# Attention and feed-forward block on eight cores: five query columns, with the first half of the queries, begin among the own tiles, and their loads alternate with the tiles'

## The chip, the cores and the metric

The program runs on all 8 NeuronCores of one Trainium2 chip, the same program on each with its own data. The time is the device time in microseconds (us) of the slowest core. Engines are named as in the profile: PE is TensorE, DVE is VectorE, ACT is ScalarE, POOL is GpSimd, SP is SyncE. DMAs here are issued by SP and by POOL; each of the two has a queue of its own that feeds the same 16 DMA engines.

## What is computed

`x` has 8192 rows of 4096 numbers. Cut to what matters:

```python
h = layernorm(x)
q = (h @ wq)            # 4096 x 4096: 32 heads of 128
k, v = h @ wk, h @ wv   # 4096 x 128: one head of keys and values for all
x = x + softmax(causal(q k^T / sqrt(128))) v @ wo
x = x + layernorm(x) @ W_base.T + b_base + lora(layernorm(x))   # top 2 of 8 experts
```

The change touches only the stage ahead of the attention: the layer norm of the core's own rows, the query projection, and the keys and values of the first half of the sequence.

## The kernel before

Each core owns 1024 rows of `x` (8 tiles of 128 rows, 2 MB each in f32) and computes their queries, and by itself the keys and values of the whole sequence, 16 groups of 512 rows. Eight of these groups (`NEARLY`) are done in the stage of this case, the other eight during attention. The stage has these parts.

**Own tiles.** SP loads tile `tt` into a staging buffer `xst` inside `qr` (L1281, buffers 0 to 3 in turn; a buffer is free again when ACT has normalised its tile, `a_ap`). DVE takes its statistics (`own_stats`, L898 to L903), ACT computes the scale and writes the normalised tile in bf16 to `xnb` (`own_norm`, L719 to L730, one instruction of 128x4096), PE transposes it in four quarters of 8 transposes (`own_quarter`, L441), and the quarters are copied into `xnT` by ACT (quarters 0 and 2, L736) and by DVE (1 and 3, L909). An engine runs its instructions in program order, so a copy written behind the statistics of a later tile waits for that tile's load too.

**Query columns.** `wq` is cut into 32 columns of 128 (one head each). POOL loads one as f32 and the DMA writes it as bf16 (1 MB; `load_wq`, L1205) into one of two buffers. A column is used twice, for rows 0 to 511 and for rows 512 to 1023 of the core: these halves are `HALVES`, numbered `hid` 0 to 63, each 32 matmuls of 128x512 (`query_chunks`, L533) into one of two banks, and one cast by ACT into `qr` (`copy_query`, L742). The first half of a column needs tiles 0 to 3 and the second all eight. Here hids 0 and 1 are columns 0 and 1 with rows 0 to 511, their matmuls placed four at a time behind the transposes of tiles 4 to 7. POOL loads column `ot + 2` when column `ot` is done with (`p_q`).

**Keys and values.** 32 quarters of the early groups are spread over the halves by the table `EARLY_QUARTER`: behind half `hid` PE does quarter `j` (`early_quarter`, 32 matmuls, L510 and L512). POOL loads the block `xe` of a quarter (`load_early`, L1216) into one of two buffers, when PE, ACT and DVE have done with quarter `j - 2`. ACT squares the block in eight pieces (L752) and DVE adds squares and values up (L924 to L933), eight sums a quarter with each waiting for ACT. After the fourth quarter PE forms means over partitions (`mean`, `mean_square`, L483 and L493), placed behind the next half, and waits there for the last sum. Then DVE and ACT finish the group (L944 to L970), and DVE begins the next group's sums behind that. POOL's loads of columns and of blocks stand in one program order, by `hid`.

The stage's end is the cast of hid 63; the attention begins behind it. The later stages are not touched.

Of the kernel before, what the change touches and what calls it, by code (L numbers as in the profile page):

```python
# [8 lines left out]
F32 = mybir.dt.float32  # L9
BF16 = mybir.dt.bfloat16  # L10
AF = mybir.ActivationFunctionType
# [207 lines left out]
def build_nc():  # L219
# [25 lines left out]
    with held:  # L245
# [137 lines left out]
        with semstack:  # L383
            c_setup, g_const = sem("c_setup"), sem("g_const")
            c_xo = [sem(f"c_xo{i}") for i in range(4)]
# [4 lines left out]
            c_wq = [sem(f"c_wq{i}") for i in range(2)]  # L390
# [38 lines left out]
            def pe(t):  # L429
# [3 lines left out]
                def own_quarter(n):  # L433
                    tt, q = n // 4, n % 4
                    if q == 0:
                        t.wait_ge(a_ap, tt + 1)
# [83 lines left out]
                def query_chunks(hid, c0, c1):  # L520
                    ot, hh = HALVES[hid]
                    if c0 == 0:
                        t.wait_ge(c_wq[ot % 2], 16 * (ot // 2 + 1))
# [3 lines left out]
                        if hid == 2:  # L527
                            t.wait_ge(a_te, 16)
                            t.wait_ge(d_te, 16)
                        if hid >= 2:  # L530
                            t.wait_ge(a_q, hid - 1)
                    for c in range(c0, c1):
                        ins = t.matmul(qps[hid % 2], wq[ot % 2][:, c * 128:(c + 1) * 128],  # L533
                                       xnT[:, c * 1024 + hh * 512:c * 1024 + (hh + 1) * 512],
                                       start=(c == 0), stop=(c == NCHUNK - 1))
# [178 lines left out]
            def act(s):  # L714
                after_setup(s)

                def own_norm(tt):
# [58 lines left out]
                for tt in range(8):  # L776
                    if tt + 1 < 8:
# [3 lines left out]
                    if tt >= 6:  # L781
                        copy_query(tt - 6)
                for hid in range(2, 64):
# [106 lines left out]
            def dve(v):  # L890
                after_setup(v)

                def own_stats(tt):
                    v.wait_ge(c_xo[tt % 4], 16 * (tt // 4 + 1))
                    if tt >= 1:
                        v.wait_ge(d_ag, tt)
                    for c in range(8):
                        ins = v.bn_stats(stats[:, c * 6:(c + 1) * 6], xst[tt % 4][:, c * 512:(c + 1) * 512])  # L898
# [76 lines left out]
                for tt in range(8):  # L975
                    if tt + 2 < 8:
# [3 lines left out]
                for hid in range(2, 64):  # L980
# [210 lines left out]
            def pool(g):  # L1191
# [10 lines left out]
                def load_wq(ot):  # L1202
                    if ot >= 2:
                        g.wait_ge(p_q, LAST_HALF[ot - 2] + 1)
                    g.dma_start(wq[ot % 2][:], wqh[ot]).then_inc(c_wq[ot % 2], 16)  # L1205
# [40 lines left out]
                for hid in range(2, 64):  # L1246
# [151 lines left out]
```

## Time and profile before

| | |
|---|---|
| three runs | 2851.62, 2852.61 (median), 3235.5 us |
| the profiled execution | 2854.69 us; span of its slowest core (core 6) 2853.0 |
| spans of the eight cores | 2835.5 to 2853.0 us |
| mean granted clock | 0.986 to 0.992 |
| busy in the span | PE 2699.7 us (95%), DVE 1545.3 (54%), ACT 1428.1 (50%), POOL 126.5 |
| DMA | 280 MB moved, 98 GB/s over the span |

The profile is of one execution, on core 6. Times of rows are us from the start of the span. PE's matmuls are pipelined, so the time of one (about 0.38 us) is longer than the distance to the next (0.216 us for 512 columns at full clock). The clock is given as a share of 2.4 GHz; 0.50 is 1.2 GHz. Of a DMA the profile has the time from issue to landing.

### The profile page before, as it was taken

Reading aid. Unit: us, or ns where it says so; the run is one execution under the profiler, and the core shown is the slowest. Engines: PE = TensorE matmul, PEld = TensorE weight load, DVE = VectorE, ACT = ScalarE, POOL = GpSimd, SP = SyncE. Lnnn points to the kernel's source line nnn. Section 1 sums busy time; section 2 is a strip of 40 time slices with the busy share of each in tenths; the row PEclk is TensorE's granted clock in tenths of the full one; section 3 lists DMA queues with packets and bytes.
Section 4 is the critical chain, followed back from the end, with each engine's and each line's share of the span. In section 5 each row is a group of like instructions: output and inputs, shape, how many; then the busy total and the mean of one; then the engine's idle time right before and its main releaser. Section 6 shows DMA issues by size and latency. Waiting matters only on the chain.

```text
span 2853.0 us, 42118 instructions; the slowest of 8 cores (2835.5 to 2853.0 us)
## 1 busy us (share of the span) xinstructions
PE 2699.7 (95%) x13151; PEld 1202.8 (42%) x13151; DVE 1545.3 (54%) x2212; ACT 1428.1 (50%) x1578; POOL 126.5 (4%) x245
## 2 busy tenths in 40 slices
PE   3999999997899999999999999998999998999999
PEld 2444444442333433434343434333444454544444
DVE  6676667757787777676767676641221232312121
ACT  5443333435798998989899999940000022100000
POOL 0000000000000000000000001000010000011000
PEclk8999999999999999999999999999999999999999
DMA  9977766656030303030211201639678769388932
GB/s 266 148 115 126 123 110 122 115 95 104 1 60 1 60 1 60 1 60 16 45 30 31 45 1 16 104 60 187 156 160 161 165 172 221 109 156 178 183 95 69
DMA packets 77029, 280.04 MB, mean 98 GB/s; under 512 B 8720, under 2 KB 9104, under 8 KB 62864
## 3 DMA queue, kind: packets, MB, share of 16 engines
q0 software_dynamic: 33616, 176.24, 36.8%
q1 hardware_dynamic: 38592, 84.33, 10.3%
q10 hardware_dynamic: 4608, 16.78, 2.0%
q8 instruction: 115, 1.88, 0.3%
q14 instruction: 98, 0.80, 0.1%
HBM read 417.89 MB, written 33.55 MB: 158 GB/s over the span
## 4 chain that ended last, share of the span: by engine, by line
PE 77%; DMA 9%; DVE 5%; ACT 4%; issue 4%; DVEq 0%; ACTq 0%; SPq 0%; POOL 0%; PEldq 0%; POOLq 0%
PE big L703 25%; PE bank L634 13%; PE big L533 13%; PE big L620 13%; DMA xres<-xown 5%; ACT uring L812 3%; PE bank L579 2%; DMA qr<-xown 2%; PE bank L588 2%; PE big L510 2%; PE big L512 2%; DMA wq<-wqh 1%; PE big L642 1%; DVE kwork L1006 1%; PE bank L461 1%
## 5 line engine op out<-in xcount | busy, mean ns | idle before, releaser
L812 ACT ACTIVATE uring<-big,shift 128x1024 bf16<-128x1024 f32 (+1 forms) x1056 | 1092.0, 1115 | 82.4 <-PE big L620 65.7
L620 PE MATMUL big<-qr,KV 128*128 128x512 bf16 x2080 | 632.7, 381 | 45.3 <-ACT uring L812 37.9
L703 PE MATMUL big<-xnT,qr 128*128 128x512 bf16 x2816 | 620.8, 381 | 8.3 <-DVE xsum L1177 8.3
L634 PE MATMUL bank<-uring,KV 128*128 128x512 bf16 x2080 | 607.0, 382 | 19.7 <-DVE praw L1046 18.8
L533 PE MATMUL big<-xnT,wq 128*128 128x512 bf16 x2048 | 456.1, 381 | 11.6 <-DVE xnT L909 6.6
L703 PEld LDWEIGHTS big<-xnT,qr 128*128 128x128 bf16 x2816 | 275.3, 98 | 340.1 <-issue 15.3
L1177 DVE TENSOR_TENSOR xsum<-big,xres 128x512 f32<-128x512 f32 x128 | 88.5, 691 | 540.5 <-DMA xres<-xown 223.5
L620 PEld LDWEIGHTS big<-qr,KV 128*128 128x128 bf16 x2080 | 187.9, 98 | 349.4 <-issue 175.1
L634 PEld LDWEIGHTS bank<-uring,KV 128*128 128x128 bf16 x2080 | 202.1, 98 | 275.2 <-issue 40.2
L533 PEld LDWEIGHTS big<-xnT,wq 128*128 128x128 bf16 x2048 | 199.9, 98 | 253.2 <-issue 21.0
L1006 DVE TENSOR_TENSOR kwork<-kwork,uring 128x2048 bf16<-128x2048 bf16 x204 | 249.6, 1224 | 81.8 <-ACT uring L812 79.6
L703 PE MATMUL big<-KV,qr 128*128 128x512 bf16 x1280 | 282.4, 381 | 0.0
L1006 DVE TENSOR_TENSOR kwork<-uring 128x2048 bf16<-128x2048 bf16 x144 | 176.2, 1224 | 126.6 <-ACT uring L812 125.4
L933 DVE TENSOR_TENSOR masks<-masks,kwork 128x512 f32<-128x512 f32 x240 | 166.3, 693 | 110.4 <-ACT kwork L752 110.4
L844 ACT ACTIVATE lnvn<-mvn,epst 128x1 f32<-128x1 f32 x8 | 2.4, 296 | 384.5 <-DVE negmu L1188 384.0
L703 PEld LDWEIGHTS big<-KV,qr 128*128 128x128 bf16 x1280 | 125.6, 98 | 151.2 <-issue 2.5
L752 ACT ACTIVATE kwork<-qr 128x512 f32<-128x512 bf16 x128 | 80.6, 629 | 132.6 <-DVE masks L933 93.8
L752 ACT ACTIVATE kwork<-xe 128x512 f32<-128x512 bf16 x128 | 80.7, 630 | 100.7 <-DVE masks L933 100.7
L1023 DVE TENSOR_TENSOR kwork<-kwork 128x1024 bf16<-128x1024 bf16 x144 | 99.7, 692 | 32.4 <-DVE kwork L1006 22.3
L588 PE MATMUL bank<-xnT 128*128 128x512 bf16 x256 | 97.0, 379 | 0.0
L579 PE MATMUL bank<-xnT 128*128 128x512 bf16 x256 | 97.0, 379 | 0.0
L742 ACT CAST qr<-big 128x512 bf16<-128x512 f32 x64 | 37.0, 578 | 101.7 <-PE big L533 101.7
(139 smaller groups left out, 1816.7 us busy)
## 6 DMA issues: line engine op xcount, KB each, us to landing
wq<-wqh POOLq DMA_DIRECT2D x32, 1024.0 KB, 11.8
xnT<-xt POOLq DMA_DIRECT2D x32, 1024.0 KB, 8.9
xnT<-woh POOLq DMA_DIRECT2D x48, 512.0 KB, 24.0
xnT<-wbh POOLq DMA_DIRECT2D x40, 512.0 KB, 26.3
qr<-xown SPq DMA_DIRECT2D x8, 2048.0 KB, 23.0
qr<-xt POOLq DMA_DIRECT2D x16, 1024.0 KB, 9.9
xe<-xt POOLq DMA_DIRECT2D x16, 1024.0 KB, 10.6
xres<-xown SPq DMA_DIRECT2D x64, 256.0 KB, 9.2
```

What stands on the lines that cost most here:

```text
L533: ins = t.matmul(qps[hid % 2], wq[ot % 2][:, c * 128:(c + 1) * 128], xnT[:, c * 1024 + hh * 512:c * 1024 + (hh + 1) * 512], start=(c == 0) ...
L579: ins = t.matmul(kvb, wkv_late(c, 0), xl[jq % NL][:, (c % 8) * 512:(c % 8 + 1) * 512], start=(c == 0), stop=(c == NCHUNK - 1))
L588: ins = t.matmul(kvb, wkv_late(c, 1), xl[jq % NL][:, (c % 8) * 512:(c % 8 + 1) * 512], start=(c == 0), stop=(c == NCHUNK - 1))
L620: ins = t.matmul(to, key_tile(j), qr[:, 4096 + e * 512:4096 + (e + 1) * 512], start=True, stop=not masks)
L634: ins = t.matmul(ppv, value_tile(j), u_t(b, 1, i), start=(j == 0), stop=(j == e))
L703: ins = t.matmul(yps[n % NB], raw3[:, tt, c * 128:(c + 1) * 128], ws[s % 3][:, c * 512:(c + 1) * 512], start=(c == 0), stop=(c == 31 and s ...
L752: s.activation(sqf, xe[j % 2][:, r * 512:(r + 1) * 512], AF.Square, bias=0.0, scale=1.0).then_inc(a_sqf, 1)
L812: s.activation(u_t(b, len(tiles)), big[BUF["scores", b]][:, 0:n], AF.Exp, bias=shift[:], scale=SCALE).then_inc(a_exp, 1)
L933: v.tensor_tensor(kC if last else accs, accs, sqf, OP.add).then_inc(d_as, 1)
L1006: v.tensor_tensor(tsum, x, u_t(first + 2 * i, 4), OP.add).then_inc(d_red, 1)
L1023: v.tensor_tensor(half, x[:, 0:1024], x[:, 1024:2048], OP.add).then_inc(d_t, 1)
L1177: v.tensor_tensor(xsum[n % 2][:], yps[n % NB], xres[n % 2][:], OP.add).then_inc(d_y, 1)
```

## The change

Five things, all in this stage. The order of `HALVES` begins with columns 0 to 4 with rows 0 to 511 (hids 0 to 4), then the same columns with rows 512 to 1023 (hids 5 to 9), then both halves of each further column. Hids 0 to 4 are written right behind tile 3, as 160 single matmuls, with the quarters of tiles 4 to 7 placed behind fixed numbers of them (`QUARTER_AFTER`). Columns 2 to 4 get places of their own, in the parts of `KV` and `qr` that are free at that time. The loads: column 0 is issued when tile 2 has landed; each next column when the one ahead has landed; tile 4 waits for column 0 (and for the norm of tile 2), tile 5 for column 1, tile 6 for column 2 and tile 7 for column 3; own tiles 4, 6 and 5, 7 go to buffers 2 and 3, as queries of rows 0 to 511 are written over buffers 0 and 1. `EARLY_QUARTER` starts at hid 9 and places a quarter every 13/8 halves, in place of hid 2 and every 29/16. ACT normalises a tile in four instructions of 128x1024, and PE can transpose a quarter behind each.

```diff
-HALVES = [(0, 0), (1, 0), (0, 1), (1, 1)] + [(ot, hh) for ot in range(2, 32) for hh in range(2)]
+NFIRST = 5
+HALVES = ([(ot, hh) for hh in range(2) for ot in range(NFIRST)]
+          + [(ot, hh) for ot in range(NFIRST, 32) for hh in range(2)])
 LAST_HALF = {ot: i for i, (ot, hh) in enumerate(HALVES)}
-EARLY_QUARTER = {2 + (29 * j) // 16: j for j in range(4 * NEARLY)}
+EARLY_QUARTER = {9 + (13 * j) // 8: j for j in range(4 * NEARLY)}
+def wq_place(ot):
+    return ot if ot < NFIRST else (ot - NFIRST) % 2
+def wq_before(ot):
+    return ot - NFIRST if ot < NFIRST + 2 else ot - 2
+LOAD_AFTER = {LAST_HALF[wq_before(ot)]: ot for ot in range(NFIRST, 32)}
+FIRST_CHUNKS = [(hid, c) for hid in range(NFIRST) for c in range(NCHUNK)]
+QUARTER_AFTER = ([64 + 8 * q for q in range(4)] + [96 + 8 * q for q in range(4)]
+                 + [128 + 6 * q for q in range(4)] + [160] * 4)
...
-        xst = [qr[:, 4096 + i * 8192:12288 + i * 8192].bitcast(F32) for i in range(4)]
+        xst = [qr[:, 4096 + i * 8192:12288 + i * 8192].bitcast(F32) for i in (0, 1, 2, 3, 2, 3, 2, 3)]
...
-        xe = [qr[:, 0:4096], xe1[:]]
+        xe = [xe1[:], qr[:, 0:4096]]
+        wqs = [wq[0][:], wq[1][:], KV[:, 0:4096], KV[:, 8192:12288], qr[:, 0:4096]]
...
-                for n in range(32):
+                for n in range(16):
                     own_quarter(n)
-                    if n >= 16:
-                        query_chunks(n // 8 - 2, 4 * (n % 8), 4 * (n % 8) + 4)
-                for hid in range(2, 64):
+                n = 16
+                for i, (hid, c) in enumerate(FIRST_CHUNKS):
+                    query_chunks(hid, c, c + 1)
+                    while n < 32 and QUARTER_AFTER[n - 16] == i + 1:
+                        own_quarter(n)
+                        n += 1
+                for hid in range(NFIRST, 64):
                     query_chunks(hid, 0, NCHUNK)
...
-                    s.activation(xnb[tt % 2], xst[tt % 4], AF.Identity,
-                                 bias=negmuro[:, tt:tt + 1], scale=rstdo[:, tt:tt + 1]).then_inc(a_ap, 1)
+                    for q in range(4):
+                        s.activation(xnb[tt % 2][:, q * 1024:(q + 1) * 1024],
+                                     xst[tt][:, q * 1024:(q + 1) * 1024], AF.Identity,
+                                     bias=negmuro[:, tt:tt + 1], scale=rstdo[:, tt:tt + 1]).then_inc(a_ap, 1)
...
-                g.wait_ge(c_xo[3], 16)
+                g.wait_ge(c_xo[2], 16)
                 load_wq(0)
-                g.wait_ge(c_xo[1], 32)
-                load_wq(1)
-                g.wait_ge(c_xo[3], 32)
+                for ot in range(1, NFIRST):
+                    g.wait_ge(c_wq[ot - 1], 16)
+                    load_wq(ot)
+                g.wait_ge(c_xo[7], 16)
                 load_kv_weights()
+                g.wait_ge(p_tx, 32)
                 load_early(0)
-                g.wait_ge(p_tx, 32)
-                load_early(1)
-                for hid in range(2, 64):
-                    ot = HALVES[hid][0]
-                    if hid == LAST_HALF[ot] and ot + 2 < 32:
-                        load_wq(ot + 2)
+                for hid in range(NFIRST, 64):
+                    if hid in LOAD_AFTER:
+                        load_wq(LOAD_AFTER[hid])
+                    if hid == LAST_HALF[NFIRST - 1]:
+                        g.wait_ge(p_q, hid + 1)
+                        load_early(1)
...
                 for tt in range(8):
                     if tt >= 4:
-                        s.wait_ge(a_ap, tt - 3)
-                    s.dma_start(xst[tt % 4], xown[tt * 128:(tt + 1) * 128, :]).then_inc(c_xo[tt % 4], 16)
+                        s.wait_ge(a_ap, 4 * (tt - 1))
+                        s.wait_ge(c_wq[tt - 4], 16)
+                    s.dma_start(xst[tt], xown[tt * 128:(tt + 1) * 128, :]).then_inc(c_xo[tt], 16)
```

Two places, as the built programs have them (`[waits sem_...]` are the semaphores that an instruction waits for; `x7` counts equal rows). First DVE, from behind its copies of tile 1 on: `BN_STATS` rows are a tile's statistics, and `sem_c_xo` with a number is the landing of a tile (before, number 0 here is tile 4 and number 1 is tile 5). Before:

```order
L898 BN_STATS stats<-qr 128x6 [waits sem_c_xo0,sem_d_ag]
L898 BN_STATS stats<-qr 128x6 x7
L901 BN_AGGR mvo<-stats 128x2 [waits sem_d_st]
L903 TENSOR_SCALAR negmuo<-mvo 128x1 [waits sem_d_ag]
L909 COPY xnT<-big 128x8x128 [waits sem_p_tx]
L909 COPY xnT<-bank 128x8x128 [waits sem_p_tx]
L898 BN_STATS stats<-qr 128x6 [waits sem_c_xo1,sem_d_ag]
L898 BN_STATS stats<-qr 128x6 x7
L901 BN_AGGR mvo<-stats 128x2 [waits sem_d_st]
L903 TENSOR_SCALAR negmuo<-mvo 128x1 [waits sem_d_ag]
L909 COPY xnT<-big 128x8x128 [waits sem_p_tx]
L909 COPY xnT<-bank 128x8x128 [waits sem_p_tx]
```

The statistics of tiles 4 and 5 stand ahead of the copies of tiles 2 and 3. With the change:

```order
L951 COPY xnT<-big 128x8x128 [waits sem_p_tx]
L951 COPY xnT<-bank 128x8x128 [waits sem_p_tx]
L940 BN_STATS stats<-qr 128x6 [waits sem_c_xo4,sem_d_ag]
L940 BN_STATS stats<-qr 128x6 x7
L943 BN_AGGR mvo<-stats 128x2 [waits sem_d_st]
L945 TENSOR_SCALAR negmuo<-mvo 128x1 [waits sem_d_ag]
L951 COPY xnT<-big 128x8x128 [waits sem_p_tx]
L951 COPY xnT<-bank 128x8x128 [waits sem_p_tx]
L940 BN_STATS stats<-qr 128x6 [waits sem_c_xo5,sem_d_ag]
L940 BN_STATS stats<-qr 128x6 x7
```

The copies of tile 2 now stand ahead of the statistics of tile 4, and those of tile 3 (the second pair of copies) behind tile 4 and ahead of tile 5. Now POOL at the start, the DMAs that it issues; `wq`, `KV` and `qr` fed from `wqh` are query columns, `KV<-wkvh` is the key and value weights, and the loads from `xt` are blocks of the early groups. Before:

```order
L1205 DMA wq<-wqh 128x4096 [waits sem_c_xo3]
L1205 DMA wq<-wqh 128x4096 [waits sem_c_xo1]
L1199 DMA KV<-wkvh 128x4096 [waits sem_c_xo3]
L1199 DMA KV<-wkvh 128x4096
L1216 DMA qr<-xt 128x4096
L1216 DMA xe<-xt 128x4096 [waits sem_p_tx]
L1205 DMA wq<-wqh 128x4096 [waits sem_p_q]
L1216 DMA qr<-xt 128x4096 [waits sem_p_eq,sem_a_sqf,sem_d_ax]
L1205 DMA wq<-wqh 128x4096 [waits sem_p_q]
```

With the change:

```order
L1249 DMA wq<-wqh 128x4096 [waits sem_c_xo2]
L1249 DMA wq<-wqh 128x4096 [waits sem_c_wq0]
L1249 DMA KV<-wqh 128x4096 [waits sem_c_wq1]
L1249 DMA KV<-wqh 128x4096 [waits sem_c_wq2]
L1249 DMA qr<-wqh 128x4096 [waits sem_c_wq3]
L1243 DMA KV<-wkvh 128x4096 [waits sem_c_xo7]
L1243 DMA KV<-wkvh 128x4096
L1260 DMA xe<-xt 128x4096 [waits sem_p_tx]
L1249 DMA wq<-wqh 128x4096 [waits sem_p_q] x2
L1260 DMA qr<-xt 128x4096 [waits sem_p_q]
L1260 DMA xe<-xt 128x4096 [waits sem_p_eq,sem_a_sqf,sem_d_ax]
```

Two columns that waited for own tiles have become five, of which four wait for the column ahead; the weights of keys and values and the first block stand behind all of them.

## Rows read from the trace of the kernel before

**Rows 1.** Stretches: length, busy us of PE, PEld, DVE, ACT, POOL (instructions), clock, DMA share, GB/s.
```profile
24.00:59.20 35.20, 14.15 (x136) 12.63 (x137) 27.29 (x51) 27.79 (x29) 1.20 (x2) 0.77 1.00 288
59.20:88.80 29.60, 23.35 (x184) 13.44 (x185) 15.99 (x28) 20.88 (x19) 2.09 (x4) 0.93 0.83 163
88.80:651.60 562.80, 557.86 (x2624) 253.82 (x2624) 366.14 (x568) 210.94 (x351) 32.03 (x61) 1.00 0.69 117
```

**Rows 2.** Waits of PE from 88 to 652 us: in total, times, longest.
```profile
PE big L533 <- DMA wq<-wqh: 4.9, 2, 3.6
```

**Rows 3.** Timeline at the start: start us, us, engine, line, operation [idle before, releaser].
```profile
26.69 4.85 DVE L898 BATCH_NORM_STATS2 stats<-qr 128x6 f32<-128x512 f32 x8 [1.53 <-DMA qr<-xown]
...
52.26 4.84 DVE L898 BATCH_NORM_STATS2 stats<-qr 128x6 f32<-128x512 f32 x8 [5.21 <-DMA qr<-xown]
...
62.07 4.84 DVE L898 BATCH_NORM_STATS2 stats<-qr 128x6 f32<-128x512 f32 x8 [2.99 <-DMA qr<-xown]
...
71.57 4.85 DVE L898 BATCH_NORM_STATS2 stats<-qr 128x6 f32<-128x512 f32 x8 [2.69 <-DMA qr<-xown]
...
59.23 1.87 PE L533 MATMUL big<-xnT,wq 128*128 128x512 bf16 x4 [6.45 <-DVE xnT L909]
...
33.68 0.67 POOL L1205 DMA_DIRECT2D wq<-wqh  x1 [32.21 <-DMA qr<-xown]
```

**Rows 4.** Chain of waits: start, us, what (a transposed quarter; one query half).
```profile
84.68 0.45 PE big L441 x8
...
100.92 6.91 PE big L533 x32
```

**Rows 5.** DMA queues to 260 us: packets, MB, share of time; column landings, 96 to 652.
```profile
q0 software_dynamic: 3608, 26.31, 62.9%
q1 hardware_dynamic: 1296, 16.81, 20.4%
...
DMA to landing us min/median/max: 8.6/11.5/16.5
```

**Rows 6.** Timeline of the last own tile, ACT and PE.
```profile
78.37 3.80 ACT L730 ACTIVATE xe<-qr,negmuro,rstdo 128x4096 bf16<-128x4096 f32 x1
82.08 0.99 ACT L736 COPY xnT<-big 128x1024 bf16<-128x1024 bf16 x1
...
83.87 0.60 ACT L742 CAST qr<-big 128x512 bf16<-128x512 f32 x1
...
88.80 7.07 PE L533 MATMUL big<-xnT,wq 128*128 128x512 bf16 x32 [0.19 <-DVE xnT L909]
```

**Rows 7.** Late columns: PE's timeline, a stretch's clock, POOL's issue and its landing.
```profile
254.58 7.07 PE L533 MATMUL big<-xnT,wq 128*128 128x512 bf16 x32 [1.29 <-DMA wq<-wqh]
403.86 8.75 PE L533 MATMUL big<-xnT,wq 128*128 128x512 bf16 x32 [3.65 <-DMA wq<-wqh]
...
406.00:410.00 4.00, 4.00 (x15) 1.61 (x14) 1.35 (x3) 0.18 (x1) 0.00 (x0) 0.73 0.93 137
...
237.88 0.54 POOL L1205 DMA_DIRECT2D wq<-wqh  x1
...
wq<-wqh POOLq DMA_DIRECT2D x1, 1024.0 KB, 16.5
```

**Rows 8.** Two means on PE, sums on DVE, landings of blocks `xe` in 96 to 652.
```profile
152.56 1.02 PE L483 MATMUL bank<-kwork,selsb 128*128 128x512 f32 x2
216.66 1.02 PE L483 MATMUL bank<-kwork,selsb 128*128 128x512 f32 x2
...
161.83 0.42 DVE L924 CAST kwork<-qr 128x512 f32<-128x512 bf16 x1
...
211.01 0.69 DVE L933 TENSOR_TENSOR masks<-masks,kwork 128x512 f32<-128x512 f32 x1 [0.29 <-ACT kwork L752]
...
212.60 0.69 DVE L933 TENSOR_TENSOR kwork<-masks,kwork 128x512 f32<-128x512 f32 x1 [0.29 <-ACT kwork L752]
...
DMA to landing us min/median/max: 8.8/10.5/11.7
```

More of the change, by code:

```diff
@@ L384, in build_nc @@
             c_setup, g_const = sem("c_setup"), sem("g_const")
-            c_xo = [sem(f"c_xo{i}") for i in range(4)]
+            c_xo = [sem(f"c_xo{i}") for i in range(8)]
             d_st, d_ag, d_nm, d_te = (sem(n) for n in ("d_st", "d_ag", "d_nm", "d_te"))
@@ L389, in build_nc @@
             c_wkv, c_wkvl, p_S, a_S = sem("c_wkv"), sem("c_wkvl"), sem("p_S"), sem("a_S")
-            c_wq = [sem(f"c_wq{i}") for i in range(2)]
+            c_wq = [sem(f"c_wq{i}") for i in range(NFIRST)]
             p_q, a_q = sem("p_q"), sem("a_q")
@@ L434, in own_quarter @@
                     tt, q = n // 4, n % 4
-                    if q == 0:
-                        t.wait_ge(a_ap, tt + 1)
+                    t.wait_ge(a_ap, n + 1)
                     if n >= 4:
@@ L521, in query_chunks @@
                     ot, hh = HALVES[hid]
+                    w = wqs[wq_place(ot)]
                     if c0 == 0:
-                        t.wait_ge(c_wq[ot % 2], 16 * (ot // 2 + 1))
+                        t.wait_ge(c_wq[wq_place(ot)], 16 * (1 + (ot >= NFIRST) * ((ot - NFIRST) // 2 + 1)))
                         if hid == 0:
@@ L526, in query_chunks @@
                             t.wait_ge(d_te, 8)
-                        if hid == 2:
+                        if hid == NFIRST:
                             t.wait_ge(a_te, 16)
@@ L532, in query_chunks @@
                     for c in range(c0, c1):
-                        ins = t.matmul(qps[hid % 2], wq[ot % 2][:, c * 128:(c + 1) * 128],
+                        ins = t.matmul(qps[hid % 2], w[:, c * 128:(c + 1) * 128],
                                        xnT[:, c * 1024 + hh * 512:c * 1024 + (hh + 1) * 512],
@@ L775, in act @@
                 own_norm(0)
-                for tt in range(8):
-                    if tt + 1 < 8:
+                for tt in range(4):
+                    if tt + 1 < 4:
                         own_norm(tt + 1)
@@ L780, in act @@
                     own_copy(4 * tt + 2)
-                    if tt >= 6:
-                        copy_query(tt - 6)
-                for hid in range(2, 64):
+                own_norm(4)
+                copy_query(0)
+                own_norm(5)
+                copy_query(1)
+                own_copy(16)
+                own_copy(18)
+                own_norm(6)
+                copy_query(2)
+                own_copy(20)
+                own_copy(22)
+                own_norm(7)
+                copy_query(3)
+                own_copy(24)
+                own_copy(26)
+                copy_query(4)
+                own_copy(28)
+                own_copy(30)
+                for hid in range(NFIRST, 64):
                     now = EARLY_QUARTER.get(hid)
@@ L893, in own_stats @@
                 def own_stats(tt):
-                    v.wait_ge(c_xo[tt % 4], 16 * (tt // 4 + 1))
+                    v.wait_ge(c_xo[tt], 16)
                     if tt >= 1:
@@ L897, in own_stats @@
                     for c in range(8):
[L898 removed]
+                        ins = v.bn_stats(stats[:, c * 6:(c + 1) * 6], xst[tt][:, c * 512:(c + 1) * 512])
                     ins.then_inc(d_st, 1)
@@ L975, in dve @@
                 for tt in range(8):
-                    if tt + 2 < 8:
+                    if tt < 2:
                         own_stats(tt + 2)
@@ L979, in dve @@
                     own_copy(4 * tt + 3)
-                for hid in range(2, 64):
+                    if 2 <= tt < 6:
+                        own_stats(tt + 2)
+                for hid in range(NFIRST, 64):
                     now = EARLY_QUARTER.get(hid)
@@ L1202, in load_wq @@
                 def load_wq(ot):
-                    if ot >= 2:
-                        g.wait_ge(p_q, LAST_HALF[ot - 2] + 1)
-                    g.dma_start(wq[ot % 2][:], wqh[ot]).then_inc(c_wq[ot % 2], 16)
+                    if ot >= NFIRST:
+                        g.wait_ge(p_q, LAST_HALF[wq_before(ot)] + 1)
+                    g.dma_start(wqs[wq_place(ot)], wqh[ot]).then_inc(c_wq[wq_place(ot)], 16)
                 def load_early(j):
@@ L1235, in load_bias @@
                         c_bias[n % 3], 16)
-                g.wait_ge(c_xo[3], 16)
+                g.wait_ge(c_xo[2], 16)
                 load_wq(0)
-                g.wait_ge(c_xo[1], 32)
-                load_wq(1)
-                g.wait_ge(c_xo[3], 32)
+                for ot in range(1, NFIRST):
+                    g.wait_ge(c_wq[ot - 1], 16)
+                    load_wq(ot)
+                g.wait_ge(c_xo[7], 16)
                 load_kv_weights()
+                g.wait_ge(p_tx, 32)
                 load_early(0)
-                g.wait_ge(p_tx, 32)
-                load_early(1)
-                for hid in range(2, 64):
-                    ot = HALVES[hid][0]
-                    if hid == LAST_HALF[ot] and ot + 2 < 32:
-                        load_wq(ot + 2)
+                for hid in range(NFIRST, 64):
+                    if hid in LOAD_AFTER:
[3 more added lines that the diff above has]
+                        load_early(1)
                     j = EARLY_QUARTER.get(hid)
```

## The prediction

> **What bounds the kernel now.** Read the stretches first [rows 1]. From 88.80 to 651.60 us TensorE (PE) is busy 557.86 of 562.80 us at clock 1.00, so nothing there can be won but the rest; its waits there come to 4.9 us, all for a query column's load [rows 2]. Ahead of it lies the start, where the core's own eight tiles come in: from 24 to 59.20 us PE has work for 14.15 us, and from 59.20 to 88.80 for 23.35. The DMA share in that table is 1.00 from 24 to 59.20, and 0.83 behind it. So PE waits at the start for data, and the data wait for the DMA engines. What ends PE's wait for the first query matmul is a VectorE copy, 6.45 us [rows 3]: VectorE stood in the statistics of tile 5, which began at 52.26 when the tile landed, with the copies of tile 3 queued behind. The last tile landed at 71.57, and the first matmul that needs all tiles began at 88.80, with two halves behind it and 62 to come.
>
> **The start, price by price.** The change gives PE five halves (a column with 512 queries, 32 matmuls, 6.91 us at full clock [rows 4]) where it had two, so three halves, 20.7 us, leave the saturated stretch, if tile 7 is done no later. That "if" is the whole question, because five columns must now land among the tiles where two did. Up to 260 us SP's queue moved 16.81 MB, eight tiles, in 20.4% of the time of 16 engines: 6.6 us a tile. POOL's moved 26.31 MB in 62.9%, which is 6.5 us for each 1.05 MB column as written [rows 5]. Eight tiles and two columns are 66 us of DMA time, and with five 85: three columns add 19.6 us to engines that were full.
>
> Now step by step. Tile 2 lands at 26.6 (VectorE starts on it at 26.69 [rows 3]); column 0 is issued then, not at 33.68. Tile 3 and column 0 need 6.6 + 6.5 = 13.1 us of the engines, so column 0 lands near 40.3. From there each column waits for the one ahead, and tile 3+k for column k-1, so four pairs (tile 4 with column 1, up to tile 7 with column 4) run one behind the other. A pair costs 13.1 us of engines and a start in which they stand empty. No row shows such a hand-over; the nearest is the fastest landing of a column, 8.6 us for 6.5 us of work [rows 5], so 2.1 us. I take 15.2 us a pair, and keep 0 and 2.1 as the ends for the empty part. Column 4 then lands at 40.3 + 60.8 = 101.1. Within a pair the tile is ahead: with a column beside it a tile took 62.07 to 71.57 or 52.26 to 62.07, 9.7 us [rows 3]. Tile 7 lands at 40.3 + 45.6 + 2.1 + 9.7 = 97.7, against 71.5.
>
> Two clean effects of the copies' new places. In the row order of VectorE tile 3's copies stand behind the statistics of tile 4, no longer tile 5. But tile 4 lands at 40.3 + 2.1 + 9.7 = 52.1, as tile 5 did, so the first query matmul begins at about 58.9: no gain. From there PE has 160 query matmuls (34.5 us) and 16 quarters of transposes at 0.45 us each [rows 4] until 101.1, and so waits for columns 3 and 4, not for its own speed.
>
> Tile 7, landed, took 71.57 to 78.37 + 3.80 = 82.2 to be normalised, 10.6 us, and 6.6 us from there to 88.80 [rows 3, 6]. Normalising in four pieces instead of one adds three starts; nearest is the 0.1 us between ScalarE's short instructions, so 0.3. The sixth half starts at 97.7 + 10.6 + 0.3 + 6.6 = 115.2. The other way to it, column 4: 101.1, its 6.9 us and three quarters 1.35, a cold start of 2.2 (four matmuls took 1.87 us at 59.23, against three distances of 0.216 and one length of 0.38, 1.03, at half clock), then one cast and two copies, 2.6 [rows 6]: 114.2. I take 115.2. Before, the same state (five halves done) was 88.80 + 3 x 6.91 = 109.5. **First term: +5.7 us.**
>
> **The saturated stretch.** Without its waits it is the same work: 562.8 - 4.9 - 1.7 (below). Two things change.
>
> (a) The old waits. 1.29 us at 254.58 and 3.65 at 403.86 were for columns whose load was queued on POOL behind a key-side load that waited for ScalarE: the one issued at 237.88 landed 16.5 us later, just too late [rows 7]. Behind the second, 32 matmuls took 8.75 us instead of 7.07: 1.7 us of half clock (0.73 granted over 406 to 410). The new table moves these places. Where two quarters follow each other closely (hids 35, 36) the column loaded after hid 37 has about 15.2 us, and may be late by 1.3, but ahead of a longer wait, (b), that absorbs it. **Second term: -4.9 - 1.7 = -6.6 us.**
>
> (b) The new table packs the 32 key and value quarters closer: one in 1.625 halves, not 1.8125. A group of four now spans 7 or 6 halves from one mean to the next: means behind hids 14, 21, 27, 34, 40, 47, 53, 60, so three short ones. Before, 7 halves took 152.56 to 216.66, 64.1 us, so 6 take 57.2. Meanwhile VectorE and ScalarE must form 32 sums, a pitch of 1.59 us (211.01 to 212.60): 31 pitches and the last sum's 0.69, 50.0 us. From the mean to the next group's first sum it was 152.56 to 161.83, 9.3 us. With 0.1 for the signal: 59.4 [rows 8]. PE waits at the mean for the last sum, 2.2 us in each short group; in the long ones there are 4.7 us to spare. Behind the waiting mean stand the next halves and the value transposes; nobody else is late, as ScalarE's casts are already done. **Third term: +6.6 us.** The first group starts only with hid 9 (about 143), when its first block has long landed; its second block can be loaded only when column 4's place is free, and costs the sums 4.5 us that this 7-half group has.
>
> **Sum:** +5.7 - 6.6 + 6.6 = +5.7 on the profiled 2854.69, or 2860.4; that run lies 2.1 above the median 2852.61, so 2858.3, and I say 2858. Stages behind 651.6 are unchanged and shift with it. Both signs are within 0.5%; about 2% is what a measurement of this kernel can tell from no change.
>
> A rule that would give another sum: by the Trainium skill (DMA: Bandwidth & Descriptors, Anatomy of one DMA) a transfer takes 2.0 us and its bytes by 436 GB/s. The fixed part is the 2.1 above, and it speaks against loading one by one; but a pair of 4.2 MB would then be 11.6 us, not 15.2, tile 7 some 11 us earlier and the total 2847. The rows' 6.5 us for a column of 1.05 MB written contradicts the rate, and I keep the rows.
>
> **Rivals.**
> - *No empty hand-over.* If the next load's start hides under the last one's end, four pairs take 52.4 us, tile 7 lands at 89.3 (three hand-overs and its own, 8.4 us), and the total is 2850; with lighter traffic down to 2846. For it: DMA share is 1.00 over 24 to 59.2. Against: each new pair starts only on a completed one.
> - *Clock.* Each 2.2 us wait at a mean costs 1.7 us of half clock as the 3.65 us wait did: +5, 2863. The 1.29 us wait cost nothing (7.07 us for 32), and 2.2 is nearer to it.
> - *Slower: the key-side blocks come late.* In a short group a block is issued when its buffer is free, 12.7 us (eight pitches) before it is used; they landed in 8.8 to 11.7 [rows 8]. If one per group queues behind a column and takes 16.5, it is 3.8 us late, in short groups in full: +11.4, 2870. It decides from a landing of 12.7 us on; long groups have 4.7 to spare.
> - *The change doesn't fill anything:* queries begin at 58.9 as before, and wait for columns 3 and 4. This is in my sum; if in addition the sums never hold PE, the third term falls away: 2852.
>
> **Chances.** My sum 0.38; no hand-over 0.25; clock 0.13; late blocks 0.13; sums never hold PE 0.06; the rest, contention of eight cores that load more at once among it, 0.05. The range is 2846 to 2868; late blocks at full price and half of the rest lie outside. A gain over 2% needs 57 us, more than all idle time of PE at the start; a loss of 57 would need blocks late in every group. So 0.01, 0.97, 0.02.
>
> **What would show it.** Right: column 4 landing near 101 and tile 7 near 98; the first query matmul at 58 to 60; waits of PE for columns 3 and 4 ahead of 102; hid 5 starting at 115; three waits of about 2 us at the mean, and none for columns behind it. Wrong: tile 7 under 91, so no hand-over; PE waiting for a block or for ScalarE's casts in the middle of a group; a half clock behind each wait.

## The result and the profile after

| | before | after |
|---|---|---|
| median of the comparison, 15 runs each | 2851.73 us | 2858.15 us |
| after / before | | 1.0025, 95% interval 1.0016 to 1.0034 |
| profiled execution, its longest span | 2854.69 us, 2853.0 (core 6) | 2859.86 us, 2858.1 (core 6) |
| first query matmul, core 6 / mean of 8 cores | 59.23 / 59.3 us | 64.28 / 59.5 us |
| statistics of tile 7 begin, core 6 / mean of 8 | 71.57 / 71.1 us | 98.94 / 96.7 us |
| five halves done and the sixth starts, core 6 / mean | 109.5 / 109.5 us | 115.33 / 113.4 us |
| first matmul of the attention, core 6 / mean of 8 | 652.89 / 649.9 us | 657.03 / 654.6 us |

The change makes the kernel slower by 0.25%, 6.4 us between the medians, where 5.7 was forecast. (109.5 is the start of the first whole half, 88.80 us on core 6 and 88.8 on the mean, and three halves of 6.91 us, as in the prediction.) Most of the loss stands at the start of the attention already: 4.1 us on core 6, 4.7 on the mean; what adds the rest behind it was not looked for. The ratios, here and in the table of experiments, are of executions in which no die as a whole ran at a lower granted clock, but in four of the seven such executions of c1 and c3 two cores are still about 30 us longer, at 0.98, so that these two intervals are wide. All rows below are of core 6, the core with the longest span in both profiles, unless another is named.

Stretches after, in the columns of [rows 1]:

```profile
38.00:54.00 16.00, 7.14 (x64) 6.67 (x64) 3.35 (x7) 12.07 (x14) 0.53 (x1) 1.00 0.78 192
54.00:70.00 16.00, 5.72 (x17) 2.37 (x19) 7.72 (x14) 5.42 (x7) 0.53 (x1) 0.57 0.85 203
70.00:86.00 16.00, 15.89 (x92) 8.00 (x92) 4.96 (x10) 8.39 (x11) 0.53 (x1) 1.00 0.77 198
86.00:100.00 14.00, 11.51 (x83) 6.23 (x81) 8.36 (x15) 6.22 (x10) 1.22 (x3) 1.00 0.86 222
...
115.33:657.03 541.70, 534.34 (x2481) 243.97 (x2532) 366.20 (x568) 209.43 (x348) 32.06 (x61) 1.00 0.66 116
```

Where [rows 1] had a DMA share of 1.00 until 59.20, it is 0.77 to 0.86 now, from 38 to 100 us: the engines stand partly empty at each hand-over from one load to the next. Behind it, the last row counts 2481 matmuls where [rows 1] leads to 2528 (2624 less the 96 of three halves): 47 records are missing, so PE was busy for more than its 534.34 of 541.70 us, and its waits, below, are the better measure.

The five columns and the tiles: POOL's issues with what each waited for, then the time to landing of the last column and the fourth, and of tiles 7 and 4. Two issues alike, at 54.06 and 70.71, are left out:

```profile
26.80 0.67 POOL L1249 DMA_DIRECT2D wq<-wqh  x1 [25.32 <-DMA qr<-xown]
38.71 0.53 POOL L1249 DMA_DIRECT2D wq<-wqh  x1 [11.24 <-DMA wq<-wqh]
...
86.68 0.53 POOL L1249 DMA_DIRECT2D qr<-wqh  x1 [15.45 <-DMA KV<-wqh]
...
qr<-wqh POOLq DMA_DIRECT2D x1, 1024.0 KB, 15.0
...
KV<-wqh POOLq DMA_DIRECT2D x1, 1024.0 KB, 15.4
...
qr<-xown SPq DMA_DIRECT2D x1, 2048.0 KB, 12.6
...
qr<-xown SPq DMA_DIRECT2D x1, 2048.0 KB, 17.5
```

From 38.71 to the last landing, 86.68 + 15.0 = 101.7, are four pairs of 15.7 us. The timeline of VectorE (DVE), ScalarE and PE around the last tiles; the three rows L940 are the statistics of tiles 4, 6 and 7 (56.93, 87.86, 98.94), with a copy of transposes (L951) ahead of the second:

```profile
56.93 4.85 DVE L940 BATCH_NORM_STATS2 stats<-qr 128x6 f32<-128x512 f32 x8 [12.41 <-DMA qr<-xown]
...
87.25 0.69 DVE L951 COPY xnT<-bank 128x1024 bf16<-128x1024 bf16 x1 [3.65 <-PE bank L461]
87.86 4.83 DVE L940 BATCH_NORM_STATS2 stats<-qr 128x6 f32<-128x512 f32 x8
98.94 4.84 DVE L940 BATCH_NORM_STATS2 stats<-qr 128x6 f32<-128x512 f32 x8 [2.31 <-DMA qr<-xown]
...
64.28 15.90 PE L554 MATMUL big<-xnT,wq 128*128 128x512 bf16 x62 [12.79 <-DVE xnT L951]
101.93 1.13 PE L554 MATMUL big<-xnT,qr 128*128 128x512 bf16 x4 [0.53 <-DMA qr<-wqh]
115.33 2.97 PE L554 MATMUL big<-xnT,wq 128*128 128x512 bf16 x13 [1.47 <-ACT xnT L763]
...
105.74 4.64 ACT L756 ACTIVATE xe<-qr,negmuro,rstdo 128x1024 bf16<-128x1024 f32 x4
```

Waits of PE after, in total, times and longest, from 0 to 660 us; the last line answers to [rows 2]:

```profile
PE big L461 <- ACT kwork L756: 22.8, 1, 22.8
PE big L461 <- ACT xnT L763: 16.8, 4, 5.5
PE big L554 <- DVE xnT L951: 12.8, 1, 12.8
PE bank L503 <- DVE kwork L968: 2.9, 3, 1.3
...
PE big L554 <- DMA qr<-wqh: 0.5, 1, 0.5
PE big L554 <- DMA wq<-wqh: 0.5, 1, 0.5
```

The 4.9 us for columns have become 0.5, and a new wait has come at the mean (L503), 2.9 us in three parts. One short group of it, as [rows 8] showed two means: the means, and what DVE did at the second one.

```profile
263.90 1.02 PE L503 MATMUL bank<-kwork,selsb 128*128 128x512 f32 x2
322.24 1.10 PE L503 MATMUL bank<-kwork,selsb 128*128 128x512 f32 x2 [0.97 <-DVE kwork L968]
324.15 6.21 PE L554 MATMUL big<-xnT,wq 128*128 128x512 bf16 x27
...
321.29 0.69 DVE L968 TENSOR_TENSOR kwork<-kwork,qr 128x512 f32<-128x512 f32 x1
322.27 0.69 DVE L975 TENSOR_TENSOR kwork<-masks,kwork 128x512 f32<-128x512 f32 x1 [0.29 <-ACT kwork L779]
```

The mean at 322.24 waits for the last value sum, which ends at 321.98. The last square sum begins only at 322.27, when the mean is running already.

### The profile page after: what moved, and what is told of

Its sections match the earlier page's. It is cut to its first block, busy times and chain, and to the rows that moved or that the text cites. A ratio compares the mean times of both kernels' runs of the same rounds, so it can differ in the third digit from the quotient of the medians.

```text
span 2858.1 us, 41914 instructions; the slowest of 8 cores (2839.2 to 2858.1 us)
## 1 busy us (share of the span) xinstructions
PE 2683.1 (94%) x12894; PEld 1202.7 (42%) x13151; DVE 1545.4 (54%) x2212; ACT 1434.6 (50%) x1602; POOL 126.3 (4%) x245
## 4 chain that ended last, share of the span: by engine, by line
PE 71%; DMA 9%; DVE 7%; ACT 7%; issue 5%; DVEq 0%; ACTq 0%; SPq 0%; PEldq 0%; POOLq 0%
PE big L728 25%; PE bank L659 13%; PE big L645 12%; PE big L554 10%; DMA xres<-xown 5%; ACT uring L854 4%; DVE masks L975 2%; ACT kwork L779 2%; PE bank L613 2%; PE bank L604 2%; PE big L532 1%; PE big L530 1%; DMA KV<-wqh 1%; DVE kwork L1050 1%; PE big L667 1%
## 5 line engine op out<-in xcount | busy, mean ns | idle before, releaser
L645 PE MATMUL big<-qr,KV 128*128 128x512 bf16 x2030 | 621.3, 380 | 47.1 <-ACT uring L854 38.9
L659 PE MATMUL bank<-uring,KV 128*128 128x512 bf16 x2037 | 597.8, 381 | 22.8 <-DVE praw L1090 19.5
L554 PE MATMUL big<-xnT,wq 128*128 128x512 bf16 x1817 | 408.0, 380 | 16.7 <-DVE xnT L951 12.8
L554 PEld LDWEIGHTS big<-xnT,wq 128*128 128x128 bf16 x1856 | 181.8, 98 | 236.7 <-issue 22.8
L975 DVE TENSOR_TENSOR masks<-masks,kwork 128x512 f32<-128x512 f32 x240 | 166.3, 693 | 81.0 <-ACT kwork L779 80.9
L968 DVE TENSOR_TENSOR kwork<-kwork,qr 128x512 f32<-128x512 f32 x128 | 87.6, 685 | 1.6 <-DMA qr<-xt 1.6
## 6 DMA issues: line engine op xcount, KB each, us to landing
qr<-xown SPq DMA_DIRECT2D x8, 2048.0 KB, 16.1
```

The costliest lines, as they stand in the source:

```text
L554: ins = t.matmul(qps[hid % 2], w[:, c * 128:(c + 1) * 128], xnT[:, c * 1024 + hh * 512:c * 1024 + (hh + 1) * 512], start=(c == 0), stop=(c ...
L645: ins = t.matmul(to, key_tile(j), qr[:, 4096 + e * 512:4096 + (e + 1) * 512], start=True, stop=not masks)
L659: ins = t.matmul(ppv, value_tile(j), u_t(b, 1, i), start=(j == 0), stop=(j == e))
L975: v.tensor_tensor(kC if last else accs, accs, sqf, OP.add).then_inc(d_as, 1)
```

## The experiments

Three questions: what ends last at the start, so that the five columns cost 5.8 us there on core 6 (3.9 on the mean); whether the waits at the mean are the price of the packed table; and why the old waits for columns were there. Stage marks, each the mean over the eight cores of one profiled execution:

| kernel | first query matmul | tile 7's statistics | sixth half | attention's first matmul | ratio to before (95%) |
|---|---|---|---|---|---|
| before | 59.3 | 71.1 | 109.5 (five halves) | 649.9 | 1 |
| after | 59.5 | 96.7 | 113.4 | 654.6 | 1.0025 (1.0016 to 1.0034) |
| e1 two columns under way | 63.7 | 96.8 | 114.0 | 655.2 | 1.0051 (1.0032 to 1.0070) |
| e2 tiles free | 60.2 | 93.6 | 110.8 | 652.0 | 1.0015 (0.9998 to 1.0031) |
| e3 statistics later | 51.6 | 97.0 | 113.7 | 654.9 | 1.0031 (1.0006 to 1.0057) |
| e4 narrow sums | 60.3 | 96.8 | 113.3 | 649.9 | 1.0007 (0.9995 to 1.0018) |
| c1 = e2 + e3 | 51.6 | 94.5 | 111.6 | 652.9 (cores 2 to 7) | 1.0034 (0.9964 to 1.0104) |
| c2 = c1 + e1 | 51.6 | 91.6 | 109.2 | 650.4 | one run, 2858.49 us |
| c3 = c1 + sparser table | 51.5 | 93.7 | 110.6 | 649.8 | 1.0059 (0.9998 to 1.0119) |
| c4 = c1 + tile 7's statistics early | 51.9 | 88.6 | 108.2 | 650.2 | 1.0008 (0.9992 to 1.0024) |
| c5 = c4 + sparser table | 51.7 | 88.9 | 108.3 | 648.9 | 0.9976 (0.9960 to 0.9992) |

On cores 0 and 1 of c1's profiled execution the granted clock was 0.82 from 115 to 200 us, where the others had 1.00, and the attention began at 684.5 and 682.3; they are left out of that mark. Marks differ between executions even where the code of the start is the same: five halves are done at 109.5 in before, and by the same sum at 107.9 in the kernel before with narrow sums (the first whole half starts at 88.81 and 87.15 us on the mean, and three halves are 20.73). Differences of 1 to 2 us between marks show nothing by themselves.

### Two columns under way at once

```diff
-                    g.wait_ge(c_wq[ot - 1], 16)
+                    if ot >= 2:
+                        g.wait_ge(c_wq[ot - 2], 16)
```

> Column k waits for column k-2 to have landed, no longer for column k-1, so POOL's queue always holds the next column; SP's waits stay. Theory (each hand-over leaves the DMA engines empty for about 2 us, and their work alone is 65 us from 26.6 us on): column 4 and tile 7 land by 92 to 95 us, not 101.7 and 98.9, hid 5 starts at 110 to 112 instead of 115.3, and the kernel is 3 to 6 us faster than the changed one. Rival (the engines are full anyway, or tile and column slow each other by as much): hid 5 starts at 115 and nothing moves.

The empty hand-overs are gone: in a row of its stretches (the columns of [rows 1]) the DMA share over 38 to 54 us is 1.02, where after had 0.78.

```profile
38.00:54.00 16.00, 6.91 (x64) 6.53 (x64) 2.94 (x6) 10.65 (x13) 1.06 (x2) 0.62 1.02 233
```

And yet tile 7's statistics begin no earlier, 96.8 against 96.7 on the mean. The timeline of DVE shows what holds them:

```profile
96.75 0.69 DVE L951 COPY xnT<-bank 128x1024 bf16<-128x1024 bf16 x1 [1.87 <-PE bank L461]
97.36 4.83 DVE L940 BATCH_NORM_STATS2 stats<-qr 128x6 f32<-128x512 f32 x8
```

The statistics wait for no DMA: they stand in VectorE's order directly behind copies that wait for PE's transposes, and PE places those behind query chunks. That is a second chain, almost as long as the loads: first query matmul, halves, a tile's quarters, their copies, statistics. After had it too, in the row at 87.25. As the first query matmul is 4.2 us later (two columns beside the tiles slow the tiles), the second chain is longer than in after. On this core the chain that the profile follows back from the sixth half goes that way too, through tile 4's landing, its statistics and PE's halves. So filling the hand-overs gains nothing by itself, as this experiment's rival said.

### Tiles that wait for no column

```diff
-                        s.wait_ge(c_wq[tt - 4], 16)
```

> SP issues tiles 4 to 7 as soon as their buffer is free, without waiting for a column; the columns still wait for each other. Theory (the start is bound by when the last tile lands, and that by the pairing): tile 7 lands at 80 to 86 us instead of 98.9, column 4 near 95, hid 5 starts near 107, 8 us earlier, and the kernel is about 8 us faster. Rival (the columns are what PE waits for, and freed tiles only take their bandwidth): column 4 lands at 102 or later, hid 5 starts at 114 or later, no gain.

The sixth half starts 2.6 us earlier, at 110.8, where 8 us were expected, and the attention too (652.0). It is the only one of the three edits at the start that gains alone. What stops it is the second chain again: in DVE's timeline tile 7's statistics follow a copy.

```profile
90.86 0.69 DVE L951 COPY xnT<-bank 128x1024 bf16<-128x1024 bf16 x1 [1.88 <-PE bank L461]
91.47 4.83 DVE L940 BATCH_NORM_STATS2 stats<-qr 128x6 f32<-128x512 f32 x8
```

### The copies ahead of the statistics of tile 4

```diff
-                    if 2 <= tt < 6:
+                    if tt == 3:
+                        own_stats(4)
+                        own_stats(5)
+                    if 4 <= tt < 6:
```

> On VectorE the statistics of tile 4 stand behind the copies of tile 3, so the first query matmul no longer waits for tile 4. Theory (PE's first halves are not what sets hid 5, tile 7 and column 4 are): the first query matmul starts near 46 us instead of 64.3, PE then waits for columns 2, 3 and 4 instead, hid 5 still starts at 115 within 1 us, and the time is the same within 1 us. Rival (the late first matmul is the loss): up to 18 us faster.

The first query matmul comes at 51.6 in place of 59.5 (46 was expected), and all of it is lost again: the sixth half starts at 113.7. PE's timeline and its waits from 50 to 120 us:

```profile
51.88 14.88 PE L554 MATMUL big<-xnT,wq 128*128 128x512 bf16 x64 [0.94 <-DVE xnT L951]
102.56 2.59 PE L554 MATMUL big<-xnT,qr 128*128 128x512 bf16 x6 [3.96 <-DMA qr<-wqh]
...
PE big L554 <- DMA KV<-wqh: 8.7, 2, 4.4
PE big L554 <- DMA qr<-wqh: 4.0, 1, 4.0
```

PE now runs ahead and waits 12.7 us for columns 2 to 4. The 12.8 us wait at the first query matmul was cover for their loads; without it the loads end last.

### Sums over 384 of 512 elements

```diff
-                    s.activation(sqf, xe[j % 2][:, r * 512:(r + 1) * 512], AF.Square,
+                    w = 512 if r == 0 or (j % 4 == 3 and r == 7) else 384
+                    s.activation(sqf[:, 0:w], xe[j % 2][:, r * 512:r * 512 + w], AF.Square,
```

(the two additions at L968 and L975 over the same width)

> This kernel leaves out a quarter of the elements of most of the early groups' squares and sums (384 of 512 columns in all but the first piece of a block and the last of a group), so the instructions are as many and each is shorter; the rest is unchanged. Theory (the sums hold PE at three means): the pitch falls from 1.59 to about 1.3 us, the three waits at the mean (1.0, 0.7, 1.3 us) and the longer means behind them vanish, 4.0 us in all, and the attention begins 4 us earlier than in the changed kernel, at 653. Rival (those waits are covered, or the group is bound by PE): no change; rival (the sums cost PE more than its waits show): over 6 us.

Two square sums in DVE's timeline, 1.35 us apart in place of 1.59 [rows 8]:

```profile
160.21 0.56 DVE L977 TENSOR_TENSOR masks<-masks,kwork 128x384 f32<-128x384 f32 x1 [0.32 <-ACT kwork L780]
161.56 0.56 DVE L977 TENSOR_TENSOR masks<-masks,kwork 128x384 f32<-128x384 f32 x1 [0.32 <-ACT kwork L780]
```

No wait at a mean is left on core 6, and from the sixth half to the attention it is 536.4 to 537.1 us on the eight cores, where after has 541.0 to 541.7. So the packed table costs 4.6 us on the mean (541.2 - 536.6) through the sums. The start is unchanged (113.3), and so is its loss.

### The same narrow sums in the kernel before

The edit is the one above, in the kernel before.

> The kernel before the change, leaving out a quarter of the elements of most of the early groups' squares and sums, as in e4. Theory (its late query columns come from POOL standing in a key-side load until the sums are done, so shorter sums free it): no wait of PE for a column on any core, where five cores had over 1 us, and 558 to 559 us from 88.8 us (first of the 62 whole halves) to the attention's first matmul on all cores, against up to 566. Rival (the columns are late because the DMA engines are full): the waits stay on cores 0, 3, 4 and 6.

| waits of PE for columns, us, cores 0 to 7 | |
|---|---|
| before | 4.5, 1.3, 0.4, 4.3, 3.0, 0, 4.9, 1.2 |
| before, narrow sums | 0.4, 1.0, 1.2, 0.6, 0, 0, 0, 0 |

From the first of the 62 whole halves to the attention it takes 557.1 to 558.8 us on the eight cores, where it was 557.9 to 565.1, 3.2 us less on the mean. The attention begins at 645.0, 4.9 us earlier; the other 1.7 us come from an earlier start of the first whole half (87.15 in place of 88.81), which the edit does not touch. It is one execution (2847.17 us). With shorter sums the key-side buffers come free earlier, POOL stands less long in their loads, and the columns queued behind them come in time. Small waits stay on cores 0 to 3; their cause was not looked for.

### Both edits at the start, c1, and with two columns under way, c2

> The edits of e2 and e3 together: tiles 4 to 7 wait only for their buffer, and VectorE's statistics of tile 4 stand behind the copies of tile 3. Theory (two chains of nearly equal length lead to hid 5: the paired loads, and PE's first query matmul, then the copies of tile 4 and 5 on VectorE, with the statistics of tiles 6 and 7 queued behind them; taking either away alone uncovers the other): first query matmul near 52 us, statistics of tile 7 at 84 to 88 us, column 4 near 92, and hid 5 at 104 to 107 in the mean over the cores, against 113.4, more than the 2.6 and the 0 that the two edits gave alone. Rival (the DMA engines' work alone sets the end): hid 5 at 110 or later, as with tiles freed alone.

> As c1, and the columns two in flight. Theory: no empty hand-over is left, but the columns now take bandwidth from the tiles, so tile 7 comes later than in c1 and column 4 earlier: hid 5 at 105 to 109 in the mean. If hand-overs were what costs, it would be earlier than in c1.

If the two chains were all, c1 should have had the sixth half by 107. It came at 111.6, no earlier than with e2's edit alone (110.8). In the trace tile 7 is issued near 71 and lands 14.6 us later (first row), but its statistics begin at 92.04. PE's waits from 50 to 118 us and DVE's timeline:

```profile
qr<-xown SPq DMA_DIRECT2D x1, 2048.0 KB, 14.6
...
PE big L554 <- DMA KV<-wqh: 8.9, 2, 8.4
...
91.43 0.69 DVE L951 COPY xnT<-bank 128x1024 bf16<-128x1024 bf16 x1 [3.65 <-PE bank L461]
92.04 4.83 DVE L940 BATCH_NORM_STATS2 stats<-qr 128x6 f32<-128x512 f32 x8
```

With the tiles ahead, column 3 is late by 8.4 us. PE stands before it with tile 5's quarters queued behind, the copies wait for these, and tile 7's statistics for the copies. So a late column holds up the statistics of a tile that had landed at 85.6. In c2 PE waits for no column on core 6, and tile 7 lands later (90.8), and still the sixth half comes earlier, at 109.2 on the mean. That fits: the link of c1 is the column, not the tile. c2, one run, misses its expectation of 105 to 109 by 0.2 us.

### Tile 7's statistics ahead of tile 5's copies

```diff
-                    if 4 <= tt < 6:
-                        own_stats(tt + 2)
+                    if tt == 4:
+                        own_stats(6)
+                        own_stats(7)
```

> As c1, and on VectorE the statistics of tile 7 stand ahead of the copies of tile 5 too. In c1's trace tile 7 landed at 85.6 us on core 6 and its statistics began at 92.0, behind two copies of tile 5 that PE, waiting 8.4 us for column 3, supplied late. Theory (that order of VectorE is the last thing between the landing and hid 5): statistics of tile 7 at 85 to 88 us, hid 5 at 104 to 107 in the mean over the cores (c1: 111.6), where column 4 then sets it; the attention begins at 645 to 648, ahead of the kernel before the change (649.9). Rival (the DMA engines' work sets hid 5 in any order): 109 or later.

The statistics now wait for the tile alone (DVE), PE still waits 8.61 us for column 3, and the sixth half starts at 106.52:

```profile
85.58 4.84 DVE L940 BATCH_NORM_STATS2 stats<-qr 128x6 f32<-128x512 f32 x8 [4.43 <-DMA qr<-xown]
84.44 3.57 PE L554 MATMUL big<-xnT,KV 128*128 128x512 bf16 x8 [8.61 <-DMA KV<-wqh]
106.52 5.77 PE L554 MATMUL big<-xnT,wq 128*128 128x512 bf16 x25 [1.11 <-DVE xnT L951]
```

The link through VectorE's order is shown: moved, it gives 3.4 us on the mean. Yet 108.2 is the mean, over the 107 expected, and the attention begins at 650.2 (649.3 on cores 4 to 7), not by 648. So with VectorE's order mended the start ends within what two executions differ by: 108.2, against 109.5 and 107.9 of the start before. What is left is a late column: the chain followed back on core 6 goes through columns 1, 2 and 3, the last 18.6 us from issue to landing. That c4 with two columns under way would do better, as c2 did over c1 (2.4 us), was not tested. The three columns take 19.6 us of the DMA engines ahead of tile 7, and the work that they let PE do meanwhile is 20.7 us.

### A sparser table of quarters, c3 and c5

```diff
-EARLY_QUARTER = {9 + (13 * j) // 8: j for j in range(4 * NEARLY)}
+EARLY_QUARTER = {9 + (53 * j) // 32: j for j in range(4 * NEARLY)}
```

> As c1, with a key-side quarter every 53/32 halves instead of 13/8: two groups of 6 halves instead of three. Theory (each short group holds PE at its mean by about 1.2 us plus a slower mean): from hid 5 to the attention's first matmul 539.5 to 540 us instead of 541.2, in the mean over the cores. With the start of c1 the attention begins at 644 to 647 us, 3 to 6 us ahead of the kernel before the change (649.9). Rival: the sums are late in the longer groups too, no gain over c1.

> As c4 with the sparser table of c3 (two short groups instead of three). Theory: the mean waits fall by a third, so 539.5 to 541 us from hid 5 to the attention's first matmul where no column is late; but c3 showed columns 0.2 to 5 us late again on seven cores, which would eat that. Rival: late columns cost more than the third short group did, 541 us or more in the mean.

From the sixth half to the attention c3 takes 536.2 us where no column is late, as with the narrow sums, but 539.2 on the mean. So the expectation had the step wrong: not one of three waits at the mean is gone but all, on all cores, though two groups still span 6 halves. VectorE's and PE's rows of core 5 show such a group:

```profile
317.46 0.68 DVE L968 TENSOR_TENSOR kwork<-kwork,xe 128x512 f32<-128x512 f32 x1
322.58 0.69 DVE L986 TENSOR_TENSOR kwork<-kwork 128x512 f32<-128x512 f32 x1
...
376.79 1.02 PE L503 MATMUL bank<-kwork,selsb 128*128 128x512 f32 x2
```

Both short groups have their first quarter at the very half behind which the last group's mean stands (28 and 48). There VectorE's program has four of the new group's sums (L968 at 317.46 is one) ahead of the work that finishes the last group (from L986 on), and the sums are done before the mean at 376.79 asks for them. In the table of the change every group begins one half later, and all its sums stand behind. That this order, and not the spacing alone, takes the waits away is read from the rows and not tested by itself.

The columns are what remains. Core 3 needs 546.7: the waits of before are back, 5.1 us in two. Its waits, and POOL's timeline:

```profile
PE big L554 <- DMA wq<-wqh: 5.1, 2, 3.6
...
341.49 0.53 POOL L1263 DMA_DIRECT2D xe<-xt  x1 [18.78 <-ACT kwork L779]
342.01 0.54 POOL L1252 DMA_DIRECT2D wq<-wqh  x1
```

POOL stands 18.78 us in a key-side load that waits for ScalarE's squares, and the column behind it is issued only then. So the tables trade waits of one kind for waits of another. c5 waits 3.4, 0, 1.2, 4.9, 1.5, 0, 3.3 and 0.6 us for columns on cores 0 to 7, 540.6 us for the stage. It is the only version faster than before, by 0.24% or 7 us. Its profiled execution is not a good measure of that: cores 2 and 3 ran at a mean granted clock of 0.984 and 0.981, and the attention begins only 1.0 us earlier than in before on the mean over all eight. On cores 4 to 7, at 0.986 to 0.993 in both profiles, it begins at 645.4 in place of 650.0 us, 4.6 us earlier.

## Why the prediction was right, and where not

The total held: 2858 forecast, 2858.15 measured. That it held so closely is luck in part. Of its three terms one was too large, and the others are true on core 6 only. With the third term at its measured 4.0 the sum would be 5.7 - 6.6 + 4.0 = 3.1 us, where the medians differ by 6.4; the difference behind the attention's start, which the prediction put at nothing, stayed open.

**The bound.** DMA at the start, PE behind it: e2 and e3 show it. Earlier tiles help, an earlier PE alone doesn't.

**First term, +5.7.** Measured on core 6: 115.33 - 109.5 = 5.8. On the mean over the eight cores it is 113.4 - 109.5 = 3.9, as the sixth half starts anywhere from 108.9 to 116.6. Its steps, with the forecast in brackets: column 4 landed at 101.7 (101.1), tile 7's statistics began at 98.94 (97.7), it was normalised 11.4 us later (10.9), and the sixth half started 5.0 behind that (6.6). Here 1.2 and 0.5 too little and 1.6 too much cancel. A pair took 15.7 (15.2). The chain that the profile follows back from 115.33 goes through column 4, which the prediction had ending 1.0 us ahead of tile 7's way:

```profile
86.68 15.01 DMA qr<-wqh
...
112.56 0.59 ACT qr L769
```

The two ways come together at this cast, which ScalarE reached without a gap since it began to normalise tile 7, so they end within about half a us of one another. Three steps missed:
- *"tile 4 lands at 52.1, so the first query matmul begins at about 58.9"*: tile 4's statistics began at 56.93 and the matmul at 64.28. The 9.7 us for a tile with a column beside it came from the middle of the old queue, and tile 4 took 17.5 from its issue. (The mean over the cores is 59.5, from 56.0 to 64.3, and core 6 is the latest.) That had no effect on the sixth half, as column 4 came no earlier for it (e3: 7.9 us earlier, nothing gained).
- *"so waits for columns 3 and 4"*: with its late start PE waited 0.5 us for column 4 and not at all for column 3. In e3, with an early start, the waits are there, 12.7 us.
- *normalising in four pieces, +0.3*: four pieces took 4.64 us against 3.80 [rows 6], so +0.8. The piece-wise form costs more than the gaps between short instructions.

The prediction also saw one chain only, the loads. That VectorE's order behind PE's quarters is a second one, nearly as late, was missing. It changed little in the number, but it spoils any forecast of a fix; and with both known, a third link, the late column, spoiled my own for c1.

**Second term, -6.6.** Right for core 6: 0.5 us of column waits are left, and no half clock behind them. But the waits were core 6's; other cores had 0 to 4.5 us of them. A term taken from one core's luck should be read on all eight. From the sixth half to the attention core 6 gains 1.7 us (543.4 to 541.7), while the mean loses 0.8 (540.4 to 541.2).

**Third term, +6.6.** The mechanism was right: three waits at the mean, in the three short groups, gone with narrower sums (e4). The size was not: 0.97, 0.71 and 1.25 us, 2.9 in place of 6.6 (3.5 or 3.6 on the other cores). The step that failed is *"31 pitches and the last sum's 0.69 ... PE waits at the mean for the last sum"*. I took the last square sum (L975). The mean needs the last value sum (L968) only, which ends 1.0 us before. A short group took 322.24 - 263.90 = 58.3 us, and 58.7 and 58.6 in the others, where 59.4 was forecast and 57.2 is PE's own work: 1.1 + 1.5 + 1.4 = 4.0. With 5.8 - 6.6 + 4.0 + 0.5 (the wait left for a column) it is 3.7, against 4.1 measured on core 6.

**The rivals.**
- *No empty hand-over*: wrong as to the fact, shares of 0.77 to 0.86; and e1 shows that it wouldn't have given the 8 us.
- *Clock*: it did not come about, as the waits were 0.71 to 1.25 us; what one of 2.2 would cost was not seen. Behind the 0.97 us wait 27 matmuls took 6.21 us, and the granted clock was 1.00:

```profile
324.00:328.00 4.00, 3.95 (x18) 1.76 (x18) 1.84 (x3) 1.88 (x4) 0.00 (x0) 1.00 0.82 135
```

- *Late key-side blocks*: not seen; PE's waits hold none for a block behind 115 us.
- *Sums never hold PE*: that is e4, 4.7 us less by the attention, 1.0007.

The 2.0 us and 436 GB/s that the Trainium skill (DMA: Bandwidth & Descriptors, Anatomy of one DMA) gives for a transfer on GpSimd's path would have made it an estimated 11.6 us a pair. The trace has 15.7, so the rows were the better source, as forecast.

## What to carry to other kernels

Before loads are drawn forward to fill a wait, count the DMA time that they put ahead of the last load that everything needs (19.6 us here), and set it against the work that they let the engine do meanwhile (20.7): no gain of the start over before was shown in the end. Chains of nearly equal length hide each other: one edit gained 2.6 us, one nothing, both together no more than the first, and only with a third, in VectorE's order, 5.2. Look in the in-order queues for what stands behind an instruction that waits for another engine, and ask before each edit what ends next. And read a stage mark on all cores before it becomes a term: the start cost 5.8 us on core 6 and 3.9 on the mean. For a wait, read in the code which result the waiting instruction needs, and count up to that one, not to the end of the loop.

## What was not expected of the hardware

- **The same load takes very different times.** A tile of 2048 KB took 17.5 us from issue to landing when it was issued with a column on engines that had just run empty, and 12.6 three tiles later. A column took 11.4 us as the first, 14.8 to 16.1 in pairs, and 18.6 in c4 (column 3, with two tiles beside it). To price a load by its share of the engines (6.5 or 6.6 us) gave the rate of the whole, and not when the one that counts lands.
- **A wait of about 1 us at a mean left the clock at 1.00**, as the 1.29 us one of [rows 7] did. Longer ones did not: the granted clock was 0.50 in both stretches below, the first behind 12.79 us of waiting, the second behind one of 3.24 us for ScalarE at 100.80 and the 0.53 us for column 4.

```profile
64.00:68.00 4.00, 3.72 (x9) 1.37 (x10) 0.00 (x0) 4.00 (x4) 0.00 (x0) 0.50 0.98 213
103.00:105.00 2.00, 1.78 (x12) 1.18 (x12) 1.44 (x5) 0.29 (x1) 0.00 (x0) 0.50 0.99 168
```
